# Four of the twenty input loads of a fused audio-tower kernel issued by ScalarE instead of SyncE

## The chip, the cores and the metric

The kernel runs on all 8 cores of one Trainium2 chip. Each core computes 16 of the 128 sequences by itself; nothing is exchanged between cores. The metric is the device time of the slowest core in microseconds. Each time is that of one execution, and the medians below are over executions of the same kernel.

## The reference, cut to what matters

Three stages follow one another on rows of 256 channels: a convolution over pairs of time steps with two layer norms around a gelu, an attention block, and a feed-forward block with quantised weights and activations.

```python
xp = x.reshape(B, T // 2, 2, C)                         # 128 x 125 x 2 x 256
fused = jnp.einsum('btkc,ock->bto', xp, conv_w) + conv_b
fused = _layernorm(fused, ln1_g, ln1_b)
y = jax.nn.gelu(fused + jnp.mean(xp, axis=2), approximate=False)
h = _layernorm(y, ln2_g, ln2_b)
...
n = _layernorm(h)                                       # without gain or shift
scores = jnp.einsum('bsd,de,bte->bst', n, qk, n) / 16   # causal
h = h + jnp.einsum('bst,btd,de->bse', softmax(scores), n, ov)
...
def _weight_quant(w):
    scale = 1.0 / jnp.clip(jnp.mean(jnp.abs(w)), 1e-05)
    return jnp.clip(jnp.round(w * scale), -1.0, 1.0) / scale
gate = silu(_bitlinear(n3, w_gate)); up = _bitlinear(n3, w_up)
h = h + _bitlinear(gate * up, w_down)
```

The scale of the weights is a mean over the whole matrix, so all of `w_gate`, `w_up` and `w_down` has to be on the chip before the first of them can be rounded.

## The kernel before, in words

The 16 sequences of a core are worked on in 8 pairs (p = 0 to 7; sequences i = 2p and 2p + 1). Every engine runs through a list of steps written out by hand, such as `conv:4` or `gelu:0`; the number is the pair or the sequence. No scheduler changes these lists. Steps wait for each other through semaphores, one for each kind of step, and each load has a semaphore of its own.

The loads are issued by SyncE ahead of all else, in the order of `LOADS`, without a wait between them:

```python
LOADS = ("conv_w0", "bias", "first_xT0", "conv_w1", "b1", "first_xT1", "ln1", "xT1", "xT2", "ln2", "qk", "ov",
         "xT3", "xT4", "w_raw0", "w_raw1", "w_raw2", "xT5", "xT6", "xT7")
```

`conv_w0` and `conv_w1` are the halves of the convolution weights (256 KB each, tile `conv_sb`). `bias` (64 KB, tile `bias_c`) and `ln1` (128 KB, tile `vec`) are broadcasts: the access pattern has step 0 over the partitions, so that 64 and 128 partitions read the same 1 KB of HBM; `ln2` reads 2 KB of it for 128 partitions. `b1` (tile `b1_cols`, `b_cols` in the profile) is 8 bytes for each partition. `first_xT0` and `first_xT1` are the sequences of pair 0 (2000 bytes for each partition), `xT1` to `xT7` the other pairs (4000 bytes for each partition). `w_raw0` to `w_raw2` are `w_gate`, `w_up` and `w_down`, 1 MB each.

The steps around the start, with the lines of the profile:

- TensorE first does 11 matmuls on a tile of ones (L1343), then `conv:0` (L1179 for the four products of a sequence, L1182 for the bias), `turn_x:0` (L1191, a transposition of `zx`), `conv:1`, `turn_x:1`, `conv:2`, `conv:3`, `turn_x:2`, `turn_x:3`, `conv:4`, `weight_total` (L1168), `conv:5`. `conv:p` needs the pair's `xT`, both halves of the weights and `bias_rows`. `conv:4` uses the bank of `conv:2` and waits until VectorE's `scale_1:4` and `scale_1:5` (L908) have read it. `weight_total` waits for `weight_abs` of all three matrices.
- VectorE begins with `bias_parts` and `bias_rest` (L770 to L776, after `bias`), then `double_ln1` (L782, L783, after `ln1` and `b1`), `sum_x:0` (L828) and the statistics of `conv:0`. Much later in its list, `stats_2:0` waits for `gelu:0`, and the two `scale_1` that free the bank stand behind it.
- ScalarE begins with `attn_hi:0` (L607), which waits for `qk`, then `gelu:0` (L617), `attn_hi:1`, which waits for `ov`, `gelu:1`, and `weight_abs:0` and `weight_abs:1` (L611). `weight_abs:2`, which waits for `w_down`, comes after two `gelu_sum`.
- GpSimd begins with constants, then `sum_x:1` (L460, after `xT1` and `double_ln1`) and small steps of the norms.

Of the kernel before, what the change touches and what calls it, by code (L numbers as in the profile page):

```python
# [14 lines left out]
P = 128  # L15
# [13 lines left out]
BIAS_COPIES = 32  # L29
# [107 lines left out]
               for step in TENSOR_ORDER.split() if "/" in step}  # L137
ENGINE_OF = {step: name for name, steps in ORDERS.items() for step in steps}

LOADS = ("conv_w0", "bias", "first_xT0", "conv_w1", "b1", "first_xT1", "ln1", "xT1", "xT2", "ln2", "qk", "ov",  # L140
         "xT3", "xT4", "w_raw0", "w_raw1", "w_raw2", "xT5", "xT6", "xT7")


# [21 lines left out]
def build_audio_tower(nc, x_turned, conv_w, bias, b1, lns, qk, ov, w_gate, w_up, w_down, out):  # L165
    PAIRS = x_turned.shape[0]
    T, NSEQ, C = out.shape
    CC = C // P
    KC = 2 * CC
# [7 lines left out]
    with ExitStack() as ctx:  # L177
        def sb(name, shape, dt=F32):
            return ctx.enter_context(nc.sbuf_tensor(name, shape, dt))

        def sem(name):
            return ctx.enter_context(nc.semaphore(name))
# [13 lines left out]
        conv_sb = sb("conv_sb", [P, KC, C])  # L196
        bias_c = sb("bias_c", [2 * BIAS_COPIES, C])
        bias_hi = sb("bias_hi", [2 * BIAS_COPIES, C], F32R)
        bias_rows = sb("bias_rows", [2 * BIAS_COPIES, C], F32R)
        b1_cols = sb("b1_cols", [P, CC])  # L200
        vec = sb("vec", [P, 3, C])
        g1x2, g2, b2 = (vec[:, k, :] for k in range(3))
        qk_sb = sb("qk_sb", [P, CC, C])
        ov_sb = sb("ov_sb", [P, CC, C])
# [3 lines left out]
        w_raw = [sb(f"w_raw{t}", [P, 2 * F]) for t in range(3)]  # L208
# [6 lines left out]
        xT = sb("xT", [P, NSEQ, KC, T])  # L215
# [30 lines left out]
             "neg_max", "p_sum", "p_inv", "q_top", "q_inv", "q_scale", "step_gate", "step_up",  # L246
             "step_quant", "u_max", "u_top", "u_inv", "u_scale", "step_down"))

        loaded = {name: sem(f"loaded_{name}") for name in LOADS}
        ones_filled = sem("ones_filled")  # L250
        filled = sem("filled")
        padded = sem("padded")
# [5 lines left out]
        turned_u = [sem(f"turned_u{k}") for k in range(2 * U16_BUFS)]  # L258
        finished = {(stage, name): sem(f"{stage}_on_{name}")
                    for stage, name in sorted({(stage, name) for (stage, _), name in ENGINE_OF.items()  # L260
                                               if name != "sync"})}

        def done(stage, n):

            name = ENGINE_OF[stage, n]
            steps = ORDERS[name]
            return finished[stage, name], sum(s == stage for s, _ in steps[:steps.index((stage, n)) + 1])

        def both_done(stage, p):

            (sem_0, count_0), (sem_1, count_1) = (done(stage, i) for i in seqs(p))
            if ENGINE_OF[stage, PAIR * p] == ENGINE_OF[stage, PAIR * p + 1]:
                return [(sem_0, max(count_0, count_1))]
            return [(sem_0, count_0), (sem_1, count_1)]
# [9 lines left out]
        def q_turned(p):  # L284

            if by_pe("turn_q", p):
                return done("copy_qT", p)
            k = dma_q.index(p)
            return turned_q[k % len(turned_q)], 16 * (k // len(turned_q) + 1)

        def u_turned(i):
            if by_pe("turn_u", i):
                return done("copy_uT", i)
            k = dma_u.index(i)
            return turned_u[k % len(turned_u)], 16 * (k // len(turned_u) + 1)

        def q16_slot(p):
            return dma_q.index(p) % Q_BUFS

        def u16_slot(i):  # L300
            return dma_u.index(i) % U16_BUFS
# [33 lines left out]
        def signal(stage, n):  # L335
            return finished[stage, ENGINE_OF[stage, n]]
# [16 lines left out]
        def pair(p):  # L353
            return slice(PAIR * p, PAIR * p + PAIR)

        def both(vector):
            return vector[0:T, :].rearrange("p (a c) -> p a c", a=1).broadcast_to([T, PAIR, C])

        block = ctx.enter_context(nc.Block())

        @block.sync
        def _(sp):
            def load(name):
                if name.startswith("conv_w"):
                    half = int(name[len("conv_w"):])
                    js = slice(half * (KC // 2), (half + 1) * (KC // 2))
                    sp.dma_start(conv_sb[:, js, :], conv_w[:, js, :]).then_inc(loaded[name], 16)
                elif name == "bias":
                    sp.dma_start(bias_c[:, :], bass.AP(bias.tensor, bias.offset, [[0, 2 * BIAS_COPIES], [1, C]])
                                 ).then_inc(loaded[name], 16)  # L370
                elif name == "b1":
                    sp.dma_start(b1_cols[:, :], b1).then_inc(loaded[name], 16)
                elif name == "ln1":
                    sp.dma_start(vec[:, 0:1, :], bass.AP(lns.tensor, lns.offset, [[0, P], [1, C]])
                                 ).then_inc(loaded[name], 16)
                elif name == "ln2":
                    sp.dma_start(vec[:, 1:3, :], bass.AP(lns.tensor, lns.offset + C, [[0, P], [1, 2 * C]])
                                 ).then_inc(loaded[name], 16)
                elif name == "qk":
                    sp.dma_start(qk_sb[:, :, :], qk).then_inc(loaded[name], 16)  # L380
                elif name == "ov":
                    sp.dma_start(ov_sb[:, :, :], ov).then_inc(loaded[name], 16)
                elif name.startswith("w_raw"):
                    t = int(name[len("w_raw"):])
                    sp.dma_start(w_raw[t][:, :], (w_gate, w_up, w_down)[t].rearrange("p a f -> p (a f)")
                                 ).then_inc(loaded[name], 16)
                elif name.startswith("xT"):
                    p = int(name[len("xT"):])
                    sp.dma_start(xT[:, pair(p), :, :].rearrange("p n j t -> p (n j t)"),
                                 x_turned[p, :, :]).then_inc(loaded[name], 16)  # L390
                else:
                    n = int(name[len("first_xT"):])
                    sp.dma_start(xT[:, n, :, :].rearrange("p j t -> p (j t)"),
                                 x_turned[0, :, n * KC * T:(n + 1) * KC * T]).then_inc(loaded[name], 16)

            def turn_q(p):

                sp.wait_ge(*done("q_int", p))
                if p >= Q_BUFS:
                    for stage in ("make_gate", "make_up"):  # L400
                        for sem_count in both_done(stage, p - Q_BUFS):
                            sp.wait_ge(*sem_count)
                sp.dma_start_transpose(qT[:, p % Q_BUFS, :, :], q16[:, q16_slot(p), :]).then_inc(q_turned(p)[0], 16)

            def turn_u(i):
                sp.wait_ge(*done("u_int", i))
                if i >= UT_BUFS:
                    sp.wait_ge(*done("down", i - UT_BUFS))
                sp.dma_start_transpose(uT[:, i % UT_BUFS, :, :], u16[:, u16_slot(i), :]).then_inc(u_turned(i)[0], 16)

            def store(k):

                i0, i1 = (PAIR * k, PAIR * k + PAIR) if k < PAIRS - 1 else (NSEQ - PAIR + k - PAIRS + 1,) * 2
                i1 += k >= PAIRS - 1
                for i in range(i0, i1):
                    sp.wait_ge(*done("add_ffn", i))
                for r0, r1 in ROWS:
                    sp.dma_start(out[r0:r1, i0:i1, :], rows[r0:r1, i0:i1, :]).then_inc(stored, 16)

            for name in LOADS:  # L420
                load(name)
            steps = {"turn_q": turn_q, "turn_u": turn_u, "store": store}
            for stage, n in ORDERS["sync"]:
                steps[stage](n)
            sp.wait_ge(stored, 16 * len(ROWS) * (PAIRS - 1 + PAIR))

        @block.gpsimd
        def _(pool):
# [17 lines left out]
            def double_ln1(_):  # L446
                pool.wait_ge(loaded["ln1"], 16)
                pool.wait_ge(loaded["b1"], 16)
                pool.tensor_scalar(g1x2[:, :], g1x2[:, :], 2.0, None, ALU.mult)
                pool.tensor_scalar(b1_cols[:, :], b1_cols[:, :], 2.0, None,  # L450
                                   ALU.mult).then_inc(signal("double_ln1", 0), 1)
# [150 lines left out]

        @block.scalar
        def _(act):
            def attn_hi_of(t):
                act.wait_ge(loaded[("qk", "ov")[t]], 16)
                act.copy(attn_hi[t][:, :, :], attn_raw[t][:, :, :]).then_inc(signal("attn_hi", t), 1)  # L607
# [154 lines left out]
        def _(dve):  # L762
# [5 lines left out]
            def bias_parts(_):  # L768
                dve.wait_ge(loaded["bias"], 16)
                dve.tensor_copy(bias_hi[:, :], bias_c[:, :]).then_inc(signal("bias_parts", 0), 1)  # L770
# [620 lines left out]
```

## Time and profile before

| | |
|---|---|
| median of 3 executions | 150.29 us (149.65 to 150.92) |
| the profiled execution: its time | 151.04 us |
| its span on the slowest core (core 3) | 149.0 us |
| spans of the eight cores | 145.1 to 149.0 us |
| busy share of the span on core 3 | PE 94%, PEld 76%, DVE 85%, ACT 72%, POOL 74% |
| DMA | 13.08 MB, nearly all on one hardware queue (q1), 31.0% of the engines' time |

PE is TensorE's matmul, PEld its weight load, DVE VectorE, ACT ScalarE, POOL GpSimd, SP SyncE; SPq rows are SyncE issuing a DMA. The time of an execution contains the span of the slowest core, from its first to its last instruction, and what lies around it. Times in rows count from the start of the span. In brackets behind a row stands the idle time of the engine just before it and what ended it.

### The profile page before, as it was taken

The numbers are of one execution on the slowest core, as the hardware profiler recorded it, in microseconds if no ns is written. First come the engines' busy times: TensorE is split into PE (matmuls) and PEld (weight loads), VectorE is DVE, ScalarE is ACT, GpSimd is POOL, SyncE is SP. The second block draws the span as 40 slices with busy tenths as digits, with TensorE's granted clock in tenths as the row PEclk, the third lists the DMA queues.
The fourth block names the chain that finished last, engine by engine and source line by source line (L and its number), as shares of the span: only waits on it lengthen the run. The fifth ranks groups of instructions, "written<-read, shape, count | busy, mean of one in ns | idle before, by whom it ended". The sixth has DMA issues, their size and how long they took to land.

```text
span 149.0 us, 3065 instructions; the slowest of 8 cores (145.1 to 149.0 us)
## 1 busy us (share of the span) xinstructions
PE 139.7 (94%) x872; PEld 113.8 (76%) x872; DVE 126.9 (85%) x367; ACT 107.5 (72%) x197; POOL 110.4 (74%) x215
## 2 busy tenths in 40 slices
PE   7887999599999999999898999999999999999991
PEld 7765777367678996998796876887887778777990
DVE  5208339997997999799999999999999998999981
ACT  3000083684784687599989999999999999998920
POOL 6004989858278992879692998949999999999650
PEclk9999999959999999999999999999999999999999
DMA  3989999970000000000000000111203303338345
GB/s 83 235 109 313 306 333 328 311 308 31 2 0 0 4 2 0 2 4 0 0 0 0 0 7 0 35 37 29 46 0 73 70 0 75 73 70 228 106 130 162
DMA packets 12729, 13.08 MB, mean 88 GB/s; under 512 B 9221, under 2 KB 9919, under 8 KB 12330
## 3 DMA queue, kind: packets, MB, share of 16 engines
q1 hardware_dynamic: 12714, 12.90, 31.0%
q8 instruction: 7, 0.11, 0.3%
q14 instruction: 8, 0.07, 0.2%
HBM read 8.75 MB, written 2.05 MB: 72 GB/s over the span
## 4 chain that ended last, share of the span: by engine, by line
PE 60%; DVE 9%; DMA 8%; POOL 7%; ACT 6%; issue 3%; SPq 3%; DVEq 0%; ACTq 0%; POOLq 0%
PE ring L1179 11%; PE ring L1210 9%; PE ring L1332 9%; DMA qk_sb<-in_qk 8%; PE up_ps L1311 8%; PE gate_ps L1311 7%; PE ring L1282 3%; PE ring L1302 3%; PE ring L1264 3%; ACT L617 2%; POOL rows L511 2%; POOL rows L516 2%; PE ring L1182 2%; PE ring L1202 2%; DVE stats L845 2%
## 5 line engine op out<-in xcount | busy, mean ns | idle before, releaser
L1179 PE MATMUL ring<-conv_sb,xT 128*125 128x256 f32 x128 | 33.3, 404 | 2.9 <-DVE rows L908 2.0
L1179 PEld LDWEIGHTS ring<-conv_sb,xT 128*125 128x125 f32 x128 | 23.7, 196 | 8.0 <-DVE rows L908 2.2
L1083 DVE TENSOR_TENSOR u<-u,up_ps 125x1024 f32<-125x1024 f32 x16 | 19.4, 1213 | 0.5 <-PE up_ps L1311 0.4
L491 POOL TENSOR_TENSOR rstd<-var_eps,neg_half 125x2 f32<-125x2 f32 x24 | 18.7, 784 | 0.8
L1088 DVE TENSOR_REDUCE u_max<-u 125x1 f32<-125x1024 f32 x16 | 19.2, 1207 | 0.0
L735 ACT ACTIVATE u<-gate_ps,step_gate 125x1024 f32<-125x1024 f32 x16 | 18.0, 1126 | 0.4 <-PE gate_ps L1311 0.3
L1311 PE MATMUL up_ps<-w_tern,qT 128*125 128x512 bf16 x64 | 16.5, 380 | 0.4 <-DVE qT L1070 0.4
L1311 PE MATMUL gate_ps<-w_tern,qT 128*125 128x512 bf16 x64 | 16.5, 380 | 0.0
L1332 PE MATMUL ring<-w_tern,uT 128*125 128x256 bf16 x128 | 16.0, 273 | 0.0
L575 POOL TENSOR_SCALAR u<-u,u_scale 125x1024 f32<-125x1024 f32 x14 | 15.8, 1129 | 0.0
L1332 PEld LDWEIGHTS ring<-w_tern,uT 128*125 128x125 bf16 x128 | 14.2, 137 | 1.1
L845 DVE BATCH_NORM_STATS2 stats<-rows 125x6 f32<-125x256 f32 x28 | 11.4, 415 | 2.5 <-ACT rows L617 2.3
L460 POOL TENSOR_SCALAR zx<-xT,b_cols 128x250 f32<-128x250 f32 x6 | 5.5, 921 | 10.1 <-DMA xT<-in_x_turned 10.1
L607 ACT CAST attn_hi<-qk_sb 128x512 fp32r<-128x512 f32 x1 | 0.6, 617 | 16.6 <-DMA qk_sb<-in_qk 16.6
L525 POOL TENSOR_TENSOR hT_lo<-hT,hT_hi 128x500 fp32r<-128x500 f32 x5 | 6.9, 1389 | 6.5 <-ACT hT_hi L666 4.2
L633 ACT ACTIVATE hn<-rows,shifta,rstda 125x256 f32<-125x256 f32 x16 | 8.9, 594 | 3.8 <-DVE shifta L883 3.8
L1311 PEld LDWEIGHTS gate_ps<-w_tern,qT 128*125 128x125 bf16 x64 | 8.2, 137 | 4.0 <-issue 0.8
L917 DVE SCALAR_TENSOR_TENSOR rows<-rows,rstd,ring 125x256 f32<-125x256 f32 x16 | 7.2, 472 | 4.4 <-issue 3.0
L1311 PEld LDWEIGHTS up_ps<-w_tern,qT 128*125 128x125 bf16 x64 | 8.1, 137 | 3.5 <-issue 0.6
L511 POOL TENSOR_TENSOR rows<-rows,vec 125x512 f32<-125x512 f32 x5 | 6.9, 1388 | 4.7 <-ACT rows L633 4.7
L586 POOL TENSOR_TENSOR rows<-ffn,rows 125x256 f32<-125x256 f32 x12 | 8.7, 739 | 1.4 <-ACT ffn L749 1.3
L633 ACT ACTIVATE n<-rows,shift,rstd 125x256 f32<-125x256 f32 x14 | 8.2, 609 | 0.3 <-POOL shift L503 0.3
(150 smaller groups left out, 384.2 us busy)
## 6 DMA issues: line engine op xcount, KB each, us to landing
xT<-in_x_turned SPq DMA_DIRECT2D x7, 500.0 KB, 11.3
out_rows<-rows SPq DMA_DIRECT2D x7, 224.0 KB
w_raw<-in_w_gate SPq DMA_DIRECT2D x1, 1024.0 KB, 13.3
w_raw<-in_w_up SPq DMA_DIRECT2D x1, 1024.0 KB, 16.8
w_raw<-in_w_down SPq DMA_DIRECT2D x1, 1024.0 KB, 19.3
conv_sb<-in_conv_w SPq DMA_DIRECT2D x2, 256.0 KB, 4.5
xT<-in_x_turned SPq DMA_DIRECT2D x2, 250.0 KB, 4.8
vec<-in_lns SPq DMA_DIRECT2D x1, 256.0 KB, 11.4
```

The costliest lines, as they stand in the source:

```text
L491: pool.tensor_tensor(rstd[k][0:T, pair(p)], var_eps[k][0:T, pair(p)], neg_half[0:T, :], ALU.pow).then_inc(signal(f"rstd_{k}", p), 1)
L511: pool.tensor_tensor(rows[0:T, pair(p), :], rows[0:T, pair(p), :], both(g2), ALU.mult).then_inc(signal("h_scale", p), 1)
L575: pool.tensor_scalar(values, values, u_scale[0:T, i:i + 1], u_rounder(i), ALU.mult, ALU.add).then_inc(signal("u_round", i), 1)
L633: act.activation(dst, src, ACT.Identity, bias=shift[k][0:T, i:i + 1], scale=rstd[k][0:T, i:i + 1]).then_inc(signal(f"norm_{k}", i), 1)
L735: act.activation(u[0:T, i % U_BUFS, :], gate_ps[0:T, :], ACT.Silu, scale=step_gate[0:T, i:i + 1]).then_inc(signal("silu", i), 1)
L845: dve.bn_stats(stats[k][0:T, i, :], src).then_inc(signal(f"stats_{k}", i), 1)
L1083: dve.tensor_tensor(u[0:T, i % U_BUFS, :], u[0:T, i % U_BUFS, :], up_ps[0:T, :], ALU.mult).then_inc(signal("times_up", i), 1)
L1088: dve.tensor_reduce(u_max[0:T, i:i + 1], u[0:T, i % U_BUFS, :], AX_X, ALU.max, apply_absolute_value=True).then_inc(signal("u_max", i), 1)
L1179: pe.matmul(dst, xT[:, PAIR * p + n, j, :], conv_sb[:, j, :], start=(j == 0), stop=False)
L1210: last = pe.matmul(dst, lhsT_of(lhsT, d), rhs_of(rhs, d), start=(k == 0 and d == 0), stop=(k == len(passes) - 1 and d == CC - 1))
L1311: last = pe.matmul(dst[0:T, hh * FH:(hh + 1) * FH], qT[:, p % Q_BUFS, (i % PAIR) * CC + c, 0:T], wT[:, c, hh * FH:(hh + 1) * FH], start=(c ...
L1332: last = pe.matmul(dst[0:T, 0:C], uT[:, i % UT_BUFS, j, 0:T], wdT[:, j, :], start=(j == 0), stop=(j == FC - 1))
```

## The change

The list of loads is cut in two. ScalarE issues `bias`, `conv_w1`, `b1` and `ln1`, in this order, ahead of its first step; SyncE issues the other sixteen in their old order. The function that issues a load takes the issuing engine as an argument and is otherwise the same, as are the semaphores, the lists of steps and all waits.

```diff
-LOADS = ("conv_w0", "bias", "first_xT0", "conv_w1", "b1", "first_xT1", "ln1", "xT1", "xT2", "ln2", "qk", "ov",
+
+SCALAR_LOADS = ("bias", "conv_w1", "b1", "ln1")
+SYNC_LOADS = ("conv_w0", "first_xT0", "first_xT1", "xT1", "xT2", "ln2", "qk", "ov",
          "xT3", "xT4", "w_raw0", "w_raw1", "w_raw2", "xT5", "xT6", "xT7")
...
-        loaded = {name: sem(f"loaded_{name}") for name in LOADS}
+        loaded = {name: sem(f"loaded_{name}") for name in SYNC_LOADS + SCALAR_LOADS}
...
+        def load(queue, name):
+            if name.startswith("conv_w"):
+                half = int(name[len("conv_w"):])
+                js = slice(half * (KC // 2), (half + 1) * (KC // 2))
+                queue.dma_start(conv_sb[:, js, :], conv_w[:, js, :]).then_inc(loaded[name], 16)
+            elif name == "bias":
+                queue.dma_start(bias_c[:, :], bass.AP(bias.tensor, bias.offset, [[0, 2 * BIAS_COPIES], [1, C]])
+                             ).then_inc(loaded[name], 16)
+            elif name == "b1":
+                queue.dma_start(b1_cols[:, :], b1).then_inc(loaded[name], 16)
+            elif name == "ln1":
+                queue.dma_start(vec[:, 0:1, :], bass.AP(lns.tensor, lns.offset, [[0, P], [1, C]])
+                             ).then_inc(loaded[name], 16)
...
-            for name in LOADS:
-                load(name)
+            for name in SYNC_LOADS:
+                load(sp, name)
...
         @block.scalar
         def _(act):
+            for name in SCALAR_LOADS:
+                load(act, name)
+
```

SyncE's row at the start of the program, before:

```order
L367 DMA conv_sb<-in_conv_w 128x512
L369 DMA bias_c<-in_bias 64x256
L393 DMA xT<-in_x_turned 128x500
L367 DMA conv_sb<-in_conv_w 128x512
L372 DMA b_cols<-in_b 128x2
L393 DMA xT<-in_x_turned 128x500
L374 DMA vec<-in_lns 128x256
L389 DMA xT<-in_x_turned 128x1000 x2
L377 DMA vec<-in_lns 128x512
L380 DMA qk_sb<-in_qk 128x512
```

The same with the change:

```order
L365 DMA conv_sb<-in_conv_w 128x512
L391 DMA xT<-in_x_turned 128x500 x2
L387 DMA xT<-in_x_turned 128x1000 x2
L375 DMA vec<-in_lns 128x512
L378 DMA qk_sb<-in_qk 128x512
```

The load of `qk` moves from the eleventh to the seventh place on SyncE. ScalarE's row at the start of the program with the change (before, the same row begins at the first table load):

```order
L367 DMA bias_c<-in_bias 64x256
L365 DMA conv_sb<-in_conv_w 128x512
L370 DMA b_cols<-in_b 128x2
L372 DMA vec<-in_lns 128x256
L612 ACT_TABLE_LOAD
L612 CAST attn_hi<-qk_sb 128x512
L622 ACT_TABLE_LOAD
L622 ACTIVATE rows<-rows 125x512
```

The four issues stand ahead of ScalarE's first table load and of `attn_hi:0`, which is the first to wait.

## Rows read from the trace of the kernel before

**Rows 1.** The cores: span, mean granted clock of TensorE.

```profile
core 2: 145.1 us, clock 1.000
core 3: 149.0 us, clock 0.989
core 4: 147.0 us, clock 1.000
```

**Rows 2.** Timeline, `weight_total` on cores 2, 3, 4: start, duration, engine, line, operation.

```profile
32.22 0.39 PE L1168 MATMUL ring<-w_abs,ones 128*128 128x3 f32 x2
36.19 0.38 PE L1168 MATMUL ring<-w_abs,ones 128*128 128x3 f32 x2
34.26 0.36 PE L1168 MATMUL ring<-w_abs,ones 128*128 128x3 f32 x2 [0.30 <-ACT u L611]
```

**Rows 3.** The chain of waits on core 3: start, duration, what.

```profile
6.17 12.39 DMA qk_sb<-in_qk
18.58 0.62 ACT attn_hi L607
19.22 1.28 ACT L617
20.51 0.64 ACT rows L617
...
30.17 3.55 PE ring L1179 x8
```

**Rows 4.** Stretches of core 3: engines' busy us; then PEclk, DMA share, GB/s.

```profile
2.00:3.00 1.00, 1.00 (x6) 1.00 (x6) 0.99 (x1) 0.01 (x1) 0.93 (x4) 1.00 0.56 205
3.00:4.00 1.00, 1.00 (x7) 1.00 (x6) 0.06 (x1) 0.00 (x0) 0.16 (x1) 1.00 1.07 108
4.00:5.00 1.00, 1.00 (x7) 1.00 (x7) 0.00 (x0) 0.00 (x0) 0.00 (x0) 1.00 0.78 103
5.00:6.00 1.00, 1.00 (x5) 0.75 (x4) 0.73 (x3) 0.00 (x0) 0.00 (x0) 1.00 0.94 326
6.00:7.00 1.00, 0.53 (x3) 0.47 (x3) 0.25 (x1) 0.00 (x0) 0.00 (x0) 1.00 1.12 344
7.00:8.00 1.00, 0.64 (x3) 0.20 (x2) 0.00 (x0) 0.00 (x0) 0.00 (x0) 1.00 1.11 121
8.00:9.00 1.00, 0.97 (x4) 0.67 (x4) 0.00 (x0) 0.00 (x0) 0.00 (x0) 1.00 1.44 53
9.00:10.00 1.00, 1.00 (x5) 0.72 (x5) 0.00 (x0) 0.00 (x0) 0.00 (x0) 1.00 0.48 68
...
30.00:32.00 2.00, 1.83 (x4) 1.49 (x5) 2.00 (x8) 1.54 (x6) 1.12 (x3) 0.50 0.89 345
```

**Rows 5.** Timeline of core 3 at the start: SyncE's issues, and who waits.

```profile
1.20 0.57 SPq L369 DMA_DIRECT2D bias_c<-in_bias  x1
...
2.41 0.43 SPq L367 DMA_DIRECT2D conv_sb<-in_conv_w  x1
2.88 0.43 SPq L372 DMA_DIRECT2D b_cols<-in_b  x1
...
3.82 0.43 SPq L374 DMA_DIRECT2D vec<-in_lns  x1
...
6.17 2.85 SPq L380 DMA_DIRECT2D qk_sb<-in_qk  x1
6.51 1.13 PE L1179 MATMUL ring<-conv_sb,xT 128*125 128x256 f32 x4 [0.47 <-DMA xT<-in_x_turned]
8.03 1.13 PE L1179 MATMUL ring<-conv_sb,xT 128*125 128x256 f32 x4 [0.39 <-DMA conv_sb<-in_conv_w]
...
11.29 0.29 DVE L782 TENSOR_SCALAR vec<-vec 128x256 f32<-128x256 f32 x1 [5.04 <-DMA vec<-in_lns]
```

**Rows 6.** `w_down`: issue, KB and us to landing (core 3); `weight_abs:2` (core 4).

```profile
12.52 0.61 SPq L385 DMA_DIRECT2D w_raw<-in_w_down  x1
w_raw<-in_w_down SPq DMA_DIRECT2D x1, 1024.0 KB, 19.3
32.05 1.91 ACT L611 ACTIVATE u<-w_raw 128x2048 bf16<-128x2048 f32 x1 [0.58 <-DMA w_raw<-in_w_down]
```

More of the change, by code:

```diff
@@ L357, in both @@
             return vector[0:T, :].rearrange("p (a c) -> p a c", a=1).broadcast_to([T, PAIR, C])
+        def load(queue, name):
[11 more added lines that the diff above has]
+                             ).then_inc(loaded[name], 16)
+            elif name == "ln2":
+                queue.dma_start(vec[:, 1:3, :], bass.AP(lns.tensor, lns.offset + C, [[0, P], [1, 2 * C]])
+                             ).then_inc(loaded[name], 16)
+            elif name == "qk":
+                queue.dma_start(qk_sb[:, :, :], qk).then_inc(loaded[name], 16)
+            elif name == "ov":
+                queue.dma_start(ov_sb[:, :, :], ov).then_inc(loaded[name], 16)
+            elif name.startswith("w_raw"):
+                t = int(name[len("w_raw"):])
+                queue.dma_start(w_raw[t][:, :], (w_gate, w_up, w_down)[t].rearrange("p a f -> p (a f)")
+                             ).then_inc(loaded[name], 16)
+            elif name.startswith("xT"):
+                p = int(name[len("xT"):])
+                queue.dma_start(xT[:, pair(p), :, :].rearrange("p n j t -> p (n j t)"),
+                             x_turned[p, :, :]).then_inc(loaded[name], 16)
+            else:
+                n = int(name[len("first_xT"):])
+                queue.dma_start(xT[:, n, :, :].rearrange("p j t -> p (j t)"),
+                             x_turned[0, :, n * KC * T:(n + 1) * KC * T]).then_inc(loaded[name], 16)
         block = ctx.enter_context(nc.Block())
@@ L362, in _ @@
         def _(sp):
[L363 to L394, printed above, removed]
             def turn_q(p):
```

## The prediction, made before the changed kernel ran

> **What bounds the kernel now.** I read the cores first: the slowest core, core 3, spans 149.0 us, core 4 147.0 and core 2 145.1 [rows 1]. Then I looked for the step from which all cores need the same time. It is TensorE's small matmul of `weight_total` (L1168), which sums the absolute weights. It starts at 32.22 us on core 2, 36.19 on core 3 and 34.26 on core 4 [rows 2]; taken from the spans, 112.9, 112.8 and 112.7 us are left. So whatever the first 36 us do differently on the cores arrives at the end nearly unchanged, and a change that touches only the loads has to be read there.
>
> What sets that start is the arrival of data, in two places. The chain of waits runs from the landing of `qk` (12.39 us after its issue at 6.17), through `attn_hi:0`, a table load and `gelu:0` on ScalarE, to TensorE's `conv:4` at 30.17 [rows 3]. ScalarE's order has `attn_hi:0` ahead of `gelu:0`, so a late `qk` holds a gelu that doesn't read it. The second place is `w_down`: issued at 12.52 and landed 19.3 us later, at 31.8, on core 3; on core 4 ScalarE starts `weight_abs:2` at 32.05, after 0.58 us of idle time put down to that landing, and `weight_total` follows 2.2 us later [rows 2, 6]. Core 3 could thus have been at 31.8 + 2.2 = 34.0 by its weights; it was at 36.19 because `conv:4` came late and its first eight matmuls took 3.55 us, in a stretch at half the granted clock (0.50 in 30 to 32, which is the 1.2 GHz level) [rows 3, 4].
>
> Why the data is late is seen in the bytes per stretch. Undisturbed, the queue moves 326 and 344 GB/s (5 to 7 us); at 3 to 5 us it moves 108 and 103, and at 7 to 10 us 121, 53 and 68 [rows 4]. In the first dip `bias` is on its way (issued at 1.20), in the second `ln1` (issued at 3.82, waited for until 11.29) [rows 5]. Both are broadcasts: 64 and 128 partitions read the same 1 KB of HBM. Against 320 GB/s the five slow stretches lose 212 + 217 + 199 + 267 + 252 = 1147 KB, or 3.6 us. They share one queue with everything else, so all later loads stand behind them. From 2 to 10 us the eight rows add up to 205 + 108 + 103 + 326 + 344 + 121 + 53 + 68 = 1328 KB.
>
> **The change, part by part.** Four issues leave SyncE: 0.57 + 0.43 + 0.43 + 0.43 = 1.86 us [rows 5]. Each SyncE load behind them is issued earlier, `qk` by up to the full 1.86. Taken alone this is worth nothing: `qk` is issued at 6.17 and waits 12.4 us for its bytes [rows 3], and `w_down` 19.3 [rows 6], so the queue is full and not hungry. Only the first loads can use it: `first_xT0` goes out 0.57 us earlier.
>
> ScalarE gains four issues ahead of its table load and `attn_hi:0`. No row shows ScalarE issuing a DMA. The nearest rows are SyncE's, 0.43 to 0.57 us each [rows 5], so about 1.9 us; if each were held up as long as SyncE's issue of `qk` (2.85 us [rows 5]), 11.4 us. Either way it is over by 12.2 us (they begin at about 0.7), and ScalarE has no other work until `qk` lands at 18.58 [rows 3]; it would be idle still with a landing at 15. I take nothing for it. POOL's and VectorE's orders are untouched; they wait for the same semaphores.
>
> The first convolution starts at 6.51 and waits for `conv_w1` until 8.03 [rows 5]. With `conv_w1` issued at about 1.3 instead of 2.41, that second wait (0.39 us of idle TensorE) goes and at best the first (0.47) too; against it, 256 KB of `conv_w1` now run beside `conv_w0` and `first_xT0`, at 326 GB/s 0.8 us. I take zero, between a gain of 0.9 and a loss of 0.8. It doesn't reach the end by itself: `conv:4` waits for VectorE on `gelu:0`, and `weight_total` for `w_down`.
>
> What counts is the bytes moved by 10 us, since `xT1`, `qk` and `w_down` stand behind the same bytes as before (the four moved loads are small enough, 449 KB, to be done by then). If the queues are served in turn, row by row, then for each broadcast row of 1 KB one row of SyncE's queue goes along: 192 rows of 2000 to 4000 bytes (the rows of `first_xT` and of `xT`), 0.38 to 0.77 MB while the broadcasts last. Today the slow stretches already move 453 KB, of which 192 are the broadcasts, so 261 KB of other data. The gain is 0.12 to 0.51 MB, at 320 GB/s 0.4 to 1.6 us; I take 1.0, the middle. The ends beyond that are 3.6 us (the dips vanish, as SyncE's queue runs at 320 GB/s beside the broadcasts) and a loss (below).
>
> Where the 1.0 us goes: `qk` lands at 17.6 in place of 18.58, `gelu:0` and `conv:4` follow; `w_down` lands at 30.8; the ready times of both waits move together, so neither takes the place of the other, and TensorE's own start, which needs `ln1` and `xT1`, moves with them. Sum: 149.0 - 1.0 = 148.0 of span, plus the 2.04 us that the profiled execution has around it (151.04 - 149.0), 150.0. That execution is 0.75 above the median of 150.29; against the median the forecast is **149.3 us**.
>
> One page bears on this. The Trainium skill, "DMA: Bandwidth & Descriptors", section "Issuing engines are not separate DMA queues", says that DMAs started by different engines run on the same 16 DMA engines and interleave, and that issuing from several saves only the sequencer's time. By that the sum would be 0 and not 1.0. The trace agrees as far as the issue time goes, which is hidden behind 12.4 us of landing; the trace of before has loads on one queue only, so no row shows what two would do in the dips.
>
> **The rivals.** *The dips vanish (gain of 1.6 to 3.6 us).* If a broadcast row holds up only its own queue, SyncE's loads flow through 3 to 10 us. For it: the neighbouring stretches reach 326 and 344 [rows 4], so the engines can. Against it: the rate falls far below what the broadcasts need, which looks like a hold-up of everything. Time 146.7 to 148.7, middle 147.7; TensorE is no limit yet, its waits for data being longer than that.
>
> *Nothing changes.* The dips stay as they are because the same bytes come from the same place through the same engines; only 1.86 us of hidden issue time is saved. Time 150.3. For it: the queue was never empty. This is the case that the skill's rule above would give. A variant ends here too: TensorE's part gets earlier, `w_down` doesn't, and the wait moves from `conv:4` to `weight_total`.
>
> *Slower: the dips get longer.* The broadcasts now keep one queue busy from the start, and in between stands `conv_w1`. If the whole of ScalarE's 449 KB passes at the rate of the slow stretches while the queues share it evenly, both together move about 110 GB/s [rows 4]: 8.2 us for 898 KB, where before 1328 KB had moved from 2 to 10. The 430 KB behind are 1.3 us at 320 GB/s; `qk` lands at 19.9, `w_down` at 33.1, time 150.3 + 1.3 = 151.6, and up to 153 if a longer wait ahead of `conv:4` halves the clock for longer than the stretch with 0.50 that core 3 has there now [rows 4]. It decides from the point where fewer than 1.3 MB have moved by 10 us.
>
> That the change doesn't do what it says can be left out: the order of both engines shows the four loads on ScalarE, ahead of its first wait.
>
> **How the numbers follow.** Partial cover, 149.3 (148.7 to 149.9): 0.38. Dips gone: 0.32. Nothing: 0.16. Slower: 0.14. One per cent, about what a measurement of this kernel can tell from no change, is 1.5 us: below 148.8 is faster, above 151.8 slower. Faster takes the 0.32 and the lower edge of the forecast, 0.40; slower is the upper part of its rival and some of the spread, 0.13; the rest, 0.47, is the same. The range reaches into the rivals on both sides: 147.0 leaves out a small part of the vanished dips, 151.2 most of the slower case.
>
> **What would show it.** In the profile after: two hardware queues; the rows of 2 to 10 us adding up to about 1.65 MB (1.33 now; 2.5 if the dips vanish); `qk` landed at about 17.6, `weight_total` near 33 to 35 on the slower cores, and still 112.8 us from there to the end. ScalarE's issues over by 4 to 5 us. If the sum of bytes is unchanged and the time is not, or if the tail is no longer 112.8, the argument is wrong. It is wrong in size if the slow stretches go while the broadcasts are still under way.

## The result: slower by 1.9%

The changed kernel takes **153.55 us** in the median of 6 executions (152.42 to 154.18), the kernel before 150.30 in 6 executions beside it (149.61 to 150.92). The ratio is 1.0194, with a 95% interval of 1.0156 to 1.0232: slower by 1.9% (the two medians are 3.25 us apart), outside the predicted range of 147.0 to 151.2. A few executions of some kernels ran in a slower state (up to 171 us for the kernel before), and the ratios leave them out. The profiled execution of the changed kernel took 154.18 us, with 152.0 of span on its slowest core, now core 7. In the lines of the profile everything behind the new function stands 5 lines further down than before (L1168 is L1173, L782 is L787).

**Cores**, span and mean granted clock, against [rows 1]:

```profile
core 2: 148.5 us, clock 0.989
core 3: 147.3 us, clock 1.000
core 7: 152.0 us, clock 0.978
```

**`weight_total`** in the timelines of cores 2, 3 and 7 (start, duration), against [rows 2]:

```profile
35.66 0.39 PE L1173 MATMUL ring<-w_abs,ones 128*128 128x3 f32 x2
34.35 0.39 PE L1173 MATMUL ring<-w_abs,ones 128*128 128x3 f32 x2
39.23 0.39 PE L1173 MATMUL ring<-w_abs,ones 128*128 128x3 f32 x2
```

From here to the end 148.5 - 35.66 = 112.8, 113.0 and 112.8 us are left, as before. On the slowest core the step came 39.23 - 36.19 = 3.04 us later, and the span is 3.0 us longer: the whole loss is made ahead of `weight_total`.

**The chain of waits** on core 7, its beginning, against [rows 3]:

```profile
2.40 12.76 DMA vec<-in_lns
15.70 1.02 DVE zx L833 x2
16.77 1.22 PE ring L1196 x4
17.99 3.41 PE ring L1184 x8
21.90 2.39 PE ring L1184 x8
25.24 1.73 PE ring L1184 x8
```

The chain no longer begins with `qk` but with `ln1` (`vec`). After it stand `double_ln1` (15.19, below) and `sum_x:0` of VectorE, `turn_x:0` of TensorE (L1196), and then nothing but TensorE's own steps up to `weight_total`. The timelines of core 7 (four issues of ScalarE; then `double_ln1` and `turn_x:0`) and of core 3 (also `attn_hi:0` and `gelu:0`):

```profile
0.74 0.54 ACTq L367 DMA_DIRECT2D bias_c<-in_bias  x1
1.31 0.58 ACTq L365 DMA_DIRECT2D conv_sb<-in_conv_w  x1
1.93 0.45 ACTq L370 DMA_DIRECT2D b_cols<-in_b  x1
2.40 1.07 ACTq L372 DMA_DIRECT2D vec<-in_lns  x1
...
15.19 0.29 DVE L787 TENSOR_SCALAR vec<-vec 128x256 f32<-128x256 f32 x1 [7.51 <-DMA vec<-in_lns]
16.77 1.22 PE L1196 MATMUL ring<-ident,zx 128*125 128x128 f32 x4 [4.71 <-DVE zx L833]
```

```profile
12.80 0.29 DVE L787 TENSOR_SCALAR vec<-vec 128x256 f32<-128x256 f32 x1 [6.73 <-DMA vec<-in_lns]
14.38 0.70 PE L1196 MATMUL ring<-ident,zx 128*125 128x128 f32 x4 [3.34 <-DVE zx L833]
15.10 0.62 ACT L612 CAST attn_hi<-qk_sb 128x512 fp32r<-128x512 f32 x1 [10.92 <-DMA qk_sb<-in_qk]
18.61 0.63 ACT L622 ACTIVATE rows<-rows 125x512 f32<-125x512 f32 x1 [1.59 <-DVE rows L922]
```

Three things are to be seen. `ln1` was issued earlier than before (2.40 against 3.82 [rows 5]) and landed later: VectorE starts with it at 12.80 in place of 11.29 on core 3, and at 15.19 on core 7. TensorE waits 3.3 and 4.7 us for what follows from it. And `qk` does what was forecast, even more: `attn_hi:0` starts at 15.10 on core 3, 3.5 us before [rows 3], but `gelu:0` now waits for VectorE instead, so the gain is worth nothing. The starts over all cores:

| step | before | changed |
|---|---|---|
| VectorE's `double_ln1`, right after `ln1` landed | 9.5 to 12.1 | 11.7 to 15.2 |
| TensorE's `turn_x:0` | 11.4 to 13.6 | 13.3 to 16.8 |
| `weight_total` | 32.2 to 36.2 | 34.4 to 39.2 |

**Stretches of core 3** (columns as in [rows 4]; the last is GB/s):

```profile
2.00:3.00 1.00, 1.00 (x6) 1.00 (x6) 0.99 (x1) 0.11 (x1) 0.93 (x4) 1.00 0.85 253
3.00:4.00 1.00, 1.00 (x7) 1.00 (x6) 0.06 (x1) 1.00 (x1) 0.16 (x1) 1.00 0.58 74
4.00:5.00 1.00, 1.00 (x7) 1.00 (x7) 0.00 (x0) 0.17 (x1) 0.00 (x0) 1.00 0.76 167
5.00:6.00 1.00, 1.00 (x5) 0.75 (x4) 0.91 (x3) 0.00 (x0) 0.00 (x0) 1.00 1.05 341
6.00:7.00 1.00, 0.52 (x3) 0.47 (x3) 0.07 (x1) 0.00 (x0) 0.00 (x0) 1.00 0.88 275
7.00:8.00 1.00, 1.00 (x6) 0.86 (x6) 0.00 (x0) 0.00 (x0) 0.00 (x0) 1.00 1.09 239
8.00:9.00 1.00, 1.00 (x5) 0.54 (x4) 0.00 (x0) 0.00 (x0) 0.00 (x0) 1.00 0.77 250
9.00:10.00 1.00, 1.00 (x6) 0.86 (x6) 0.00 (x0) 0.00 (x0) 0.00 (x0) 1.00 1.26 238
```

They add up to 1837 KB against 1328 before. On core 7 it is 1601 against 1287 before, and in the mean of the eight cores 1739 against 1518. More bytes had arrived by 10 us, and the kernel got slower: the order in which they arrive decides. On cores 1, 5 and 7 part of the dip only came later (24 to 174 GB/s from 9 to 12 us), and by 16 us no more had moved on core 7 than before (2875 KB against 2920 since 2 us).

### The profile page after: what moved, and what is told of

Read it like the earlier page. It is cut to its first block, busy times and chain, and to the rows that moved or that the text cites. A ratio compares the mean times of both kernels' runs of the same rounds, so it can differ in the third digit from the quotient of the medians.

```text
span 152.0 us, 3065 instructions; the slowest of 8 cores (147.3 to 152.0 us)
## 1 busy us (share of the span) xinstructions
PE 140.3 (92%) x872; PEld 114.6 (75%) x872; DVE 126.3 (83%) x367; ACT 107.4 (71%) x197; POOL 110.6 (73%) x215
## 4 chain that ended last, share of the span: by engine, by line
PE 70%; DMA 8%; POOL 7%; DVE 5%; ACT 4%; issue 2%; ACTq 1%; POOLq 0%; DVEq 0%
PE ring L1184 18%; PE ring L1215 9%; PE ring L1337 9%; DMA vec<-in_lns 8%; PE up_ps L1316 7%; PE gate_ps L1316 7%; PE ring L1287 3%; PE ring L1187 3%; PE ring L1307 3%; PE ring L1269 3%; PE ring L1196 3%; POOL rows L513 2%; POOL rows L518 2%; PE ring L1207 2%; PE ring L1279 1%
## 5 line engine op out<-in xcount | busy, mean ns | idle before, releaser
L1184 PEld LDWEIGHTS ring<-conv_sb,xT 128*125 128x125 f32 x128 | 24.2, 199 | 6.3 <-DMA xT<-in_x_turned 1.8
L577 POOL TENSOR_SCALAR u<-u,u_scale 125x1024 f32<-125x1024 f32 x14 | 15.7, 1126 | 0.1
L462 POOL TENSOR_SCALAR zx<-xT,b_cols 128x250 f32<-128x250 f32 x6 | 5.7, 959 | 12.6 <-DVE b_cols L788 12.6
L850 DVE BATCH_NORM_STATS2 stats<-rows 125x6 f32<-125x256 f32 x28 | 11.3, 414 | 0.1
L850 DVE BATCH_NORM_STATS2 stats<-ring 125x6 f32<-125x256 f32 x16 | 6.4, 421 | 4.4 <-PE ring L1187 4.4
L1196 PE MATMUL ring<-ident,zx 128*125 128x128 f32 x32 | 5.5, 302 | 4.7 <-DVE zx L833 4.7
L612 ACT CAST attn_hi<-qk_sb 128x512 fp32r<-128x512 f32 x1 | 0.6, 618 | 12.8 <-DMA qk_sb<-in_qk 12.8
## 6 DMA issues: line engine op xcount, KB each, us to landing
w_raw<-in_w_down SPq DMA_DIRECT2D x1, 1024.0 KB, 19.3
```

Of the source, the lines that this page charges most:

```text
L577: pool.tensor_scalar(values, values, u_scale[0:T, i:i + 1], u_rounder(i), ALU.mult, ALU.add).then_inc(signal("u_round", i), 1)
L850: dve.bn_stats(stats[k][0:T, i, :], src).then_inc(signal(f"stats_{k}", i), 1)
L1184: pe.matmul(dst, xT[:, PAIR * p + n, j, :], conv_sb[:, j, :], start=(j == 0), stop=False)
L1196: last = pe.transpose(dst[0:T, n * C + c * P:n * C + (c + 1) * P], zx[:, p % ZX_BUFS, n, c, :], ident[:, :])
```

## The experiments

The **theory** after the result: `ln1` is last in ScalarE's queue, its rows take turns with SyncE's larger rows, so it lands later; VectorE's list has it ahead of everything, and TensorE follows. The **first rival**: a second queue as such costs time. The **second rival**: it is not the place of `ln1` but the broadcasts that hold things up. All ratios are to the kernel before, with 95% intervals; "the step of `ln1`" is the start of `double_ln1`, over the eight cores.

**ln1_back.** `b1` and `ln1` return to SyncE; `bias` and `conv_w1` stay on ScalarE.

```diff
-SCALAR_LOADS = ("bias", "conv_w1", "b1", "ln1")
-SYNC_LOADS = ("conv_w0", "first_xT0", "first_xT1", "xT1", ...
+SCALAR_LOADS = ("bias", "conv_w1")
+SYNC_LOADS = ("conv_w0", "first_xT0", "b1", "first_xT1", "ln1", "xT1", ...
```

> Only `bias` and `conv_w1` are issued by ScalarE; `b1` and `ln1` stand in SyncE's queue again, where they stood before. Theory (the late `ln1` is the cause): `ln1` lands by 12 us as before, TensorE's wait ahead of `turn_x:0` is under 2.5 us, and the loss goes: 149 to 150.5 us, ratio to the kernel before 0.99 to 1.00. Rival (the second queue as such, or the later first convolution, is the cause): 152 to 154 us, ratio 1.01 to 1.02, with the first convolution after 7 us as in the changed kernel.

Measured: 149.36 us, 0.9945 (0.9909 to 0.9982), the step of `ln1` at 9.0 to 11.5. Two queues without the late `ln1` lose nothing against the kernel before, so the first rival doesn't explain the loss. (A smaller cost of the second queue shows further down, in ln1_back_rows_apart.) Timeline of core 4:

```profile
8.97 0.29 DVE L787 TENSOR_SCALAR vec<-vec 128x256 f32<-128x256 f32 x1 [2.36 <-DMA vec<-in_lns]
11.18 0.70 PE L1196 MATMUL ring<-ident,zx 128*125 128x128 f32 x4
```

**ln1_alone.** Only `b1` and `ln1` on ScalarE, all else on SyncE in its old order.

```diff
+SCALAR_LOADS = ("b1", "ln1")
+SYNC_LOADS = ("conv_w0", "bias", "first_xT0", "conv_w1", "first_xT1", "xT1", ...
```

> Only `b1` and `ln1` are issued by ScalarE; `bias` and `conv_w1` stand in SyncE's queue again, where they stood before. Theory, in the form that the place of `ln1` in its queue and the rows that take turns with it set its landing: with only 16 small rows for each DMA engine and nothing but `b1` ahead of it, `ln1` lands by 7 us, TensorE doesn't wait for VectorE ahead of `turn_x:0`, 148 to 149.5 us, ratio 0.985 to 0.995. Rival (broadcast rows on the second queue are slow wherever they stand): `ln1` lands after 11 us, 151 to 153 us.

Measured: 151.93 us, 1.0106 (1.0059 to 1.0152), a miss: the theory had 148 to 149.5. `ln1` did land early, at 1.17 + 7.2 = 8.4 us on core 1, and TensorE didn't wait for it. But `bias`, now under way together with it on the other queue, was ready at 7.9 to 9.2 only, and `conv:0` began at 9.2 to 10.3 (6.2 to 7.0 before). After this longer wait TensorE's granted clock stood at 0.50 (the 1.2 GHz level): four matmuls took 2.07 us on core 1, against 1.13 in [rows 5]. Stretches and first matmuls of core 1:

```profile
4.00:5.00 1.00, 1.00 (x9) 1.00 (x9) 0.00 (x0) 0.00 (x0) 0.00 (x0) 1.00 0.17 39
5.00:6.00 1.00, 0.30 (x3) 0.10 (x1) 0.00 (x0) 0.00 (x0) 0.00 (x0) 1.00 0.33 50
6.00:7.00 1.00, 0.00 (x0) 0.00 (x0) 0.00 (x0) 0.00 (x0) 0.00 (x0) 1.00 0.72 81
...
10.29 2.07 PE L1184 MATMUL ring<-conv_sb,xT 128*125 128x256 f32 x4 [5.00 <-DMA xT<-in_x_turned]
```

With a broadcast in each, both queues together move 39 to 81 GB/s for three microseconds, which no form of the theory had: `ln1` is not the only load that can become late.

**ln1_first.** The four loads stay on ScalarE, `b1` and `ln1` go first.

```diff
-SCALAR_LOADS = ("bias", "conv_w1", "b1", "ln1")
+SCALAR_LOADS = ("b1", "ln1", "bias", "conv_w1")
```

> The same four loads on ScalarE as in the change, in the order `b1`, `ln1`, `bias`, `conv_w1`. Theory (the landing of `ln1`, set by what is ahead of it): `ln1` lands by 7 us; now `conv_w1` is last and lands at 9 to 10, so `conv:0` ends at 12 to 13, later than in the change, but nothing waits for `ln1` after that: 149 to 151 us, ratio 0.99 to 1.005. Rival (the queue as such is the cause): as the change, ratio 1.015 to 1.02.

Measured: 155.68 us, 1.0351 (1.0295 to 1.0407): a miss, and the slowest of all. `conv_w1` takes the place of `ln1`: it landed 11.3 us after its issue on core 2, the second half of `conv:0` starts at 13.61 there, again at a granted clock of 0.50, and `turn_x:0` at 18.2 to 20.3. In both orders the load that is last on the second queue is late.

```profile
13.61 2.07 PE L1184 MATMUL ring<-conv_sb,xT 128*125 128x256 f32 x4 [3.32 <-DMA conv_sb<-in_conv_w]
```

**change_rows_apart.** The changed kernel, with the values of `bias` and `ln1` stored in HBM once for each partition, so that no two partitions read the same bytes; the same number of bytes moves. `ln2` is still a broadcast.

```diff
-                queue.dma_start(vec[:, 0:1, :], bass.AP(lns.tensor, lns.offset, [[0, P], [1, C]])
+                queue.dma_start(vec[:, 0:1, :], ln1_rows
```

> The changed kernel, but `bias` and `ln1` are stored once for each partition in HBM, so that no two partitions read the same bytes (64 and 128 KB, the same number and size of rows). Theory A (rows of the two queues take turns, and `ln1` is late for that alone): the dips get smaller but `ln1` still lands after 11 us, ratio 1.005 to 1.02. Theory B (reading the same 1 KB is what makes `ln1` slow): no stretch between 3 and 12 us under 250 GB/s, `ln1` lands by 8 us, no wait ahead of `turn_x:0`, 147.5 to 149 us, ratio 0.98 to 0.99.

Measured: 149.68 us, 0.9968 (0.9934 to 1.0001), between the ratios of the two theories. The step of `ln1` is still late, at 11.0 to 12.9, though earlier than in the change. Part of the loss is the broadcasts' (the second rival is half right). A dip is left, put down to `ln2`, which is still a broadcast: it is gone (311 and 359 GB/s) in change_all_rows_apart, where `ln2` is stored apart too. Two stretches of core 1:

```profile
11.00:12.00 1.00, 0.20 (x1) 0.00 (x0) 0.46 (x3) 0.00 (x0) 0.06 (x1) 1.00 0.75 110
12.00:13.00 1.00, 0.03 (x1) 0.03 (x1) 1.00 (x3) 0.00 (x0) 1.00 (x1) 1.00 0.88 104
```

**one_queue_rows_apart** and **change_all_rows_apart.** All three broadcasts stored apart, in the kernel before and in the changed one; the arrays in HBM hold the copies before the kernel starts. The edit of `bias` and `ln2` in the kernel before (`ln1` likewise):

```diff
-                    sp.dma_start(bias_c[:, :], bass.AP(bias.tensor, bias.offset, [[0, 2 * BIAS_COPIES], [1, C]])
+                    sp.dma_start(bias_c[:, :], bias
...
-                    sp.dma_start(vec[:, 1:3, :], bass.AP(lns.tensor, lns.offset + C, [[0, P], [1, 2 * C]])
+                    sp.dma_start(vec[:, 1:3, :], lns[:, 1:3, :]
```

> The kernel before, with all loads on SyncE, but the three broadcasts (`bias`, `ln1`, `ln2`) stored once for each partition in HBM. Theory (reading the same bytes from many partitions is what stalls the queue): no stretch between 3 and 14 us under 200 GB/s, `ln1` lands by 8 us, `qk` by 13, `weight_total` starts between 30.5 and 32 us on all cores, 145.5 to 147 us, ratio 0.97 to 0.98. Rival (the slow stretches come from many small transfers at the start): dips as before, 150 us, ratio 0.99 to 1.00.

> The changed kernel with all three broadcasts stored once for each partition. If `ln1` is late for taking turns with SyncE's larger rows, it still lands at 10 to 11.5 us here, some 3 us later than in the one-queue kernel with the same storage, and TensorE waits for VectorE ahead of `turn_x:0`: 147 to 148.5 us, ratio 0.98 to 0.99, slower than the one-queue kernel. If it was late only for the broadcast, it lands by 8 us and the two kernels agree at 145.5 to 147 us.

Measured: one queue **147.32 us, 0.9817 (0.9762 to 0.9872)**, which beats both kernels; two queues 149.81, 0.996 (0.9921 to 0.9998). Both are slower than forecast (145.5 to 147; 147 to 148.5), but the two queues are behind the one, as the first case of the expectation had it. First core 1 with one queue, then core 3 with two (stretches, timeline, and issues with KB and us to landing):

```profile
3.00:4.00 1.00, 1.00 (x7) 1.00 (x6) 0.06 (x1) 0.00 (x0) 0.16 (x1) 1.00 0.86 178
...
5.00:6.00 1.00, 1.00 (x5) 0.74 (x4) 0.55 (x2) 0.00 (x0) 0.00 (x0) 1.00 0.77 145
...
7.00:8.00 1.00, 1.00 (x6) 0.74 (x4) 0.00 (x0) 0.00 (x0) 0.00 (x0) 1.00 0.87 271
8.00:9.00 1.00, 0.90 (x5) 0.50 (x4) 0.00 (x0) 0.00 (x0) 0.00 (x0) 1.00 0.97 299
...
9.11 0.29 DVE L782 TENSOR_SCALAR vec<-vec 128x256 f32<-128x256 f32 x1 [3.55 <-DMA vec<-in_lns]
10.89 0.70 PE L1191 MATMUL ring<-ident,zx 128*125 128x128 f32 x4
vec<-in_lns SPq DMA_DIRECT2D x1, 128.0 KB, 5.3
```

```profile
7.00:8.00 1.00, 1.00 (x6) 0.89 (x5) 0.00 (x0) 0.00 (x0) 0.00 (x0) 1.00 0.92 308
8.00:9.00 1.00, 1.00 (x6) 0.51 (x4) 0.00 (x0) 0.00 (x0) 0.00 (x0) 1.00 1.06 304
...
10.54 0.29 DVE L787 TENSOR_SCALAR vec<-vec 128x256 f32<-128x256 f32 x1 [5.30 <-DMA vec<-in_lns]
12.12 0.70 PE L1196 MATMUL ring<-ident,zx 128*125 128x128 f32 x4 [0.91 <-DVE zx L833]
vec<-in_lns ACTq DMA_DIRECT2D x1, 128.0 KB, 8.1
```

The dips at 7 to 9 us are gone in both (before, core 1 moved 75 and 37 GB/s there, core 3 121 and 53 [rows 4]), so the broadcast of `ln1` made them. The first dip is another matter: with one queue it stays, though no partitions read the same bytes (178 and 145 GB/s above, 68 at 4 to 5 us on core 0), against the forecast of no stretch under 200. Bytes moved, in the mean of the eight cores:

| KB | 2 to 6 us | 6 to 10 us |
|---|---|---|
| kernel before | 812 | 706 |
| one queue, stored apart | 798 | 1112 |
| the change | 692 | 1047 |
| two queues, stored apart | 816 | 1249 |

So storing apart gains nothing before 6 us on one queue, and the cause of that first dip stays open. On two queues it does gain there: on core 3 they moved 74 and 167 GB/s at 3 to 5 us in the change, and 240 and 219 with the rows stored apart. From 3 to 4 us no core moved more than 151 GB/s in the three runs with `bias` as a broadcast ahead on ScalarE's queue (the change, ln1_back, change_clock_kept); in all five runs with two queues and `bias` stored apart, four cores moved 170 to 257. SyncE's queue has no broadcast ahead of `xT1` and `xT2`, so `bias` on ScalarE's queue holds up the other queue too.

The step of `ln1` is at 8.5 to 9.2 with one queue and 10.5 to 12.6 with two, though two had moved more by 10 us: what the second queue does by itself. With one queue the forecasts of `ln1` by 8 and `qk` by 13 (14.3 to 15.7) were too early. In the middle of the cores:

| step of `ln1`, ratio of time | one queue | two queues, as changed |
|---|---|---|
| broadcasts | 10.9, 1 | 13.5, 1.0194 |
| stored apart | 8.85, 0.9817 | 11.4, 0.996 |

The second queue costs `ln1` about 2.6 us in either row, and the broadcasts about 2.

**ln1_back_rows_apart.** `ln1_back`, with all three stored apart.

> As the run with only `bias` and `conv_w1` on ScalarE, but with the broadcasts stored once for each partition. Both queues are free of slow rows, `ln1` stands in SyncE's queue: by the theory `ln1` lands by 8 us, `conv_w1` no later than in the one-queue kernel, 145 to 147 us, ratio 0.965 to 0.98, equal to the one-queue kernel with the same storage or ahead by up to 0.5 us. If the second queue by itself costs time, it is 1 us or more behind that one.

Measured: 148.48 us, 0.9875 (0.9836 to 0.9913), 1.2 us behind the one queue where it was to be equal or ahead; the step of `ln1` at 8.1 to 9.9. By the expectation's own condition (1 us or more behind) the second queue has a cost of its own, though the two intervals overlap a little. Its place is seen: on cores 1, 3, 4 and 6 `conv:0` starts at 7.2 to 8.2, on the others at 5.4 to 6.3, and the longest spans are those of cores 1 and 3 (146.5 and 146.6 us; 143.9 to 145.2 with one queue).

The late cores have a pattern. In all five runs with two queues and `bias` stored apart (change_rows_apart, change_all_rows_apart, this one, apart_b1_on_sync and apart_half_rows) VectorE's first step after `bias` starts at 6.0 to 7.0 on four cores and at 3.9 to 4.6 on the other four, and there is always one late core in each of the pairs 0 and 1, 2 and 3, 4 and 5, 6 and 7; which one changes from run to run. With one queue and the same storage it is 4.1 to 5.0 on all. Why stays open.

**change_clock_kept.** The changed kernel with eight more matmuls on ones after `conv:0`, in TensorE's wait, into a bank not in use; they compute nothing that is needed.

```diff
+                if (stage, n) == ("conv", 0):
+                    for _ in range(WAIT_MATMULS):
+                        pe.matmul(ring[RING - 1][:, 0:P], ones[:, :], ones[:, :], start=True, stop=True)
```

> The changed kernel, with 8 more matmuls on the tile of ones (their result is overwritten) between `conv:0` and `turn_x:0`, where TensorE waits 2 to 5 us for `ln1`; about 3.6 us of work, so that the clock isn't lowered there. `ln1` is untouched. If the lower clock makes most of the loss, 150 to 151.5 us, ratio 1.00 to 1.01. If the lateness of `ln1` alone does, 152.5 to 154 us, ratio 1.015 to 1.025.

Measured: 152.26 us, 1.013 (1.0064 to 1.0195), against 1.0194 (1.0156 to 1.0232) without them. The intervals overlap. And the trace shows that the wait was not filled where it counts: on cores 1 and 3, the slowest (150.1 and 150.4 us), TensorE still waited 2.0 and 2.3 us ahead of `turn_x:0`, and the clock fell there too (0.59 and 0.53 from 16 to 18 us). What share of the loss the lower clock has is not settled.

**apart_b1_on_sync** and **apart_half_rows** ask how the two queues share, both on change_all_rows_apart. In the first, `b1` goes back to SyncE: 1 KB less on ScalarE's queue, but 128 rows of 8 bytes less (it also lets `ln1` be issued some 0.5 us earlier). In the second, `xT1` and `xT2` are loaded as two sequences each, so that rows of 4000 bytes become twice as many of 2000, with the same bytes.

```diff
-SCALAR_LOADS = ("bias", "conv_w1", "b1", "ln1")
+SCALAR_LOADS = ("bias", "conv_w1", "ln1")
...
+                    for n in range(PAIR):
+                        queue.dma_start(xT[:, PAIR * p + n, :, :].rearrange("p j t -> p (j t)"),
+                                        x_turned[p, :, n * KC * T:(n + 1) * KC * T]).then_inc(loaded[name], 16)
```

> The changed kernel with all three broadcasts stored once for each partition, and `b1` (128 rows of 8 bytes) back in SyncE's queue. If the queues take turns row by row, ScalarE's queue has 20 rows for each DMA engine ahead of the end of `ln1` where it had 28, and `ln1` lands 1 to 1.6 us earlier, at 9 to 11 us: ratio 0.985 to 0.992. If they share by bytes, 1 KB less changes nothing: `ln1` at 10.5 to 12.5 us, ratio 0.993 to 0.999.

> The changed kernel with all three broadcasts stored once for each partition, and `xT1` and `xT2` loaded as two sequences each, so that SyncE's rows beside `ln1` are 2000 bytes and not 4000 (same bytes, twice the rows). If the queues take turns row by row, each turn that `ln1` waits is half as long in the stretch of `xT1` and `xT2`, and it lands 0.8 to 1.5 us earlier, at 9.2 to 11.5 us; `xT1` and `qk` land later by as much. Ratio 0.985 to 0.997. If they share by bytes, `ln1` lands at 10.5 to 12.5 us as before.

Measured: 149.33 us, 0.9907 (0.9866 to 0.9948), the step of `ln1` at 7.6 to 9.9, even earlier than expected; and 149.25, 0.9926 (0.9882 to 0.997), at 9.6 to 10.8. By bytes neither should have moved `ln1` (10.5 to 12.6). In the middle of the cores it is 8.8 and 10.4, against 11.4 without these edits, so both runs fit turns by rows and not by bytes, with one profiled execution each. As times, the three don't differ clearly: their intervals overlap. In the first, `conv:0` started late on cores 1, 2, 5 and 6 (7.5 to 8.8), which took part of the gain. Core 3 of both:

```profile
8.57 0.29 DVE L787 TENSOR_SCALAR vec<-vec 128x256 f32<-128x256 f32 x1 [3.40 <-DMA vec<-in_lns]
11.00 0.70 PE L1196 MATMUL ring<-ident,zx 128*125 128x128 f32 x4
```

```profile
9.68 0.29 DVE L793 TENSOR_SCALAR vec<-vec 128x256 f32<-128x256 f32 x1 [4.27 <-DMA vec<-in_lns]
11.26 0.70 PE L1202 MATMUL ring<-ident,zx 128*125 128x128 f32 x4 [0.26 <-DVE zx L839]
```

**one_queue_ln1_late.** The test of the last step: one_queue_rows_apart, with `ln1` issued after `xT2`. No second queue, no broadcast, only a late `ln1`.

```diff
-LOADS = (... "first_xT1", "ln1", "xT1", "xT2", "ln2", ...
+LOADS = (... "first_xT1", "xT1", "xT2", "ln1", "ln2", ...
```

> One queue (SyncE), all three broadcasts stored once for each partition, and `ln1` issued after `xT2` instead of before `xT1`, so that it lands behind 1 MB more, at about 11.5 to 12 us. No second queue is used. If the lateness of `ln1` is the whole of the loss, this kernel is as slow as the changed kernel with the same storage: 149.3 to 150.3 us, ratio 0.993 to 1.00, with TensorE waiting 1 to 2 us ahead of `turn_x:0`. If the second queue costs something of its own, it stays near 147.5 to 148.5, ratio 0.98 to 0.987.

Measured: 151.82 us, 1.0073 (1.004 to 1.0106), against 0.9817 with `ln1` in its old place; the step of `ln1` at 12.3 to 13.2. The lateness of `ln1` by itself makes a loss of 2.6%, more than expected (149.3 to 150.3 us); `ln1` was also later than expected. Core 5:

```profile
12.89 0.29 DVE L782 TENSOR_SCALAR vec<-vec 128x256 f32<-128x256 f32 x1 [7.35 <-DMA vec<-in_lns]
14.47 0.70 PE L1191 MATMUL ring<-ident,zx 128*125 128x128 f32 x4 [3.06 <-DVE zx L828]
35.72 0.38 PE L1168 MATMUL ring<-w_abs,ones 128*128 128x3 f32 x2
```

## Why the prediction was wrong, by its own steps

**Held.** The tail of 112.8 us. That ScalarE's issues are hidden (0.54 + 0.58 + 0.45 + 1.07 us, over by 3.5; `attn_hi:0` still waited 10.9 us on core 3). The bytes by 10 us: 1.65 MB forecast, 1.84 on core 3 and 1.60 on core 7. `qk` earlier where 1.0 us was said, though the size came out at 3.5 us on core 3 and 0.6 on core 7.

**Held by half.** That the dips come from the broadcasts. Stored apart on one queue, the dip at 7 to 10 us goes. The early one, which the prediction put down to `bias`, stays in about the same size (812 and 798 KB from 2 to 6 us), so of the 1147 KB that the prediction counted, the 212 + 217 = 429 of 3 to 5 us aren't shown to be the broadcasts'.

**Failed: the step that the four moved loads "are small enough, 449 KB, to be done by then" (by 10 us), and that "TensorE's own start, which needs `ln1` and `xT1`, moves with them".** The bytes were counted as one sum, and who arrives first was left out. `ln1`, the last of the four, landed at 12.8 us on core 3 and at 15.2 on core 7, which is 1.5 and 3.1 us later than before, and TensorE's start moved the wrong way. `ln1` stood behind 1205 KB in one queue, itself included (256 + 64 + 250 + 256 + 1 + 250 + 128). In its new place ScalarE's 64 + 128 + 128 + 128 = 448 rows up to its last one take turns with as many of SyncE's; row against row, these are all of `conv_w0`, `first_xT0`, `first_xT1` and half of `xT1`, 1006 KB, so that 449 + 1006 = 1455 KB pass before it. That is 250 KB more, at 320 GB/s an estimate of 0.8 us: the prediction's own rule of turns gave the sign. Without the broadcasts 2.6 us were measured; on the four cores with early first loads `ln1` is at 10.5 to 11.3, still some 2 us later than with one queue. Equal turns, row against row, explain less than half of that. Whether the turns favour SyncE's queue isn't settled. For the Trainium skill, "DMA: Bandwidth & Descriptors", section "Queues, rings and completion order", each DMA engine goes round the queues that have work and takes a packet of several descriptors from each; the two runs on rows agree that turns and not bytes are shared, and can't tell a turn of one row from one of several.

**What is late next.** The prediction read the chain that ended last on core 3, through `qk`. TensorE's own list was nearly as long: from `turn_x:0` to `weight_total` it takes 34.35 - 14.38 = 19.97 us on core 3, at full clock; before, core 6 needed 19.7 and core 2 20.8. Core 6 of before had no wait in between: ln1_alone shows 19.6 us for the same list on all cores. So the prediction's "TensorE is no limit yet" was wrong there. An early `qk` and more bytes could win little without an early `turn_x:0`, and in the change each microsecond of delay there comes through whole. On core 7 it is 39.23 - 16.77 = 22.46: after its wait of 4.7 us TensorE's granted clock stood at 0.50 (the 1.2 GHz level), and eight matmuls took 3.41 us in place of 1.73. The low clock thus has 22.46 - 19.97 = 2.5 us of the 39.23; but the slowest core before had a stretch at that level too (eight matmuls in 3.55 us [rows 3]), so this isn't 2.5 us of the loss. `w_down` landed at 11.77 + 19.3 = 31.1 on core 7 and set nothing.

**The rivals.** "Slower" had the sign and nearly the size (151.6 to 153), but not the mechanism: it was to decide below 1.3 MB by 10 us, and more than that had moved. The rival "nothing changes" held for the issue time alone. It is what the Trainium skill would give ("DMA: Bandwidth & Descriptors", section "Issuing engines are not separate DMA queues"); here the interleaving was not neutral, since it made the small load wait 2.6 us longer, and the measurement decides.

**Shown and not shown.** Shown: that `ln1` back on SyncE takes the loss away; that a late `ln1` makes such a loss without a second queue; that the broadcasts add about 2 us to the lateness of `ln1`. Borne out by two runs: that turns go by rows. Not settled: the clock's share, the size of a queue's turn, what makes the first dip, and why one core of each pair gets its first loads late with two queues.

## What to carry to other kernels

A second queue doesn't only add to the rate: it changes which load arrives first, and here a load of small rows at its end waited for many larger rows of the other queue. So before a load is moved, ask what the consumer's list needs first, and count what passes before that load's last row in the old and the new order. Values that many partitions read from one place in HBM may be worth storing once for each partition: here this alone took 1.8% off (0.9762 to 0.9872), on one queue and with every order as it was.

## What the runs showed of the hardware that was not expected

- A broadcast of 128 rows from 1 KB of HBM slows what shares its queue: 37 to 121 GB/s at 7 to 9 us on cores 1 and 3 before, 271 to 308 with the rows stored apart (core 1 with one queue, core 3 with two). It can hold up the other queue too: 74 and 167 GB/s at 3 to 5 us on core 3 of the change, 240 and 219 stored apart. With a broadcast on each of two queues, core 1 of ln1_alone moved 39 to 81 GB/s for 3 us.
- 128 rows of 8 bytes moved the landing of another load of that queue by over 2 us (the step of `ln1` at 10.5 to 12.6 with `b1` ahead of it, at 7.6 to 9.9 without, of which some 0.5 us may be its earlier issue).
- With two queues and `bias` stored apart, `bias` came 1.7 to 2.9 us later on one core of each of the pairs 0 and 1, 2 and 3, 4 and 5, 6 and 7 than on the other, in all five runs (VectorE's first step after it at 6.0 to 7.0 us against 3.9 to 4.6). With one queue no core was late (4.1 to 5.0).
